# Four blocks in one launch: the opening transposes of x moved into the first attention, and three cast slots for the quantisation in the first feed-forward

### Which function is being tuned?

```python
def _L0_attn_ref(x, W_qkv, W_out, s):            # 32 query heads, 8 key heads, head size 64
    q, k, v = jnp.split(x @ W_qkv, (NQ * HD, (NQ + NKV) * HD), axis=-1)
    q = _apply_rope(q...); k = _apply_rope(k...)  # rotations
    attn = jnp.where(mask, -jnp.inf, einsum(q, k) * sm_scale)
    w = softmax(concatenate([attn, sink]))[..., :-1]
    return einsum(w, v).reshape(B, L, NQ * HD) @ W_out

def _L0_ffn_ref(x, lut, gate_idx, up_idx, down_idx):   # weights are lut[idx], inner width 1376
    return (silu(x @ gate.T) * (x @ up.T)) @ down.T

def ternary_quant(w_fp32, g=64):                 # used by the last feed-forward
    w = w_fp32.astype(bfloat16); w_g = w.reshape(-1, g)
    scale = clip(mean(abs(w_g), axis=-1), 1e-08, None)
    w_hat = clip(round(w_g / scale), -1, 1) * scale
    return w + (w_hat - w)

x = layernorm(x + L0_attn(x)); x = layernorm(x + L0_ffn(x))
x = layernorm(x + L1_attn(x)); x = layernorm(x + L1_ffn(x))
```

### Which lines change?

The first stage goes away as a stage. Its loads, transposes, copies and subtractions move into the first attention's opening: batch 0 is transposed while the weights of the first head group are loaded, batch 1 after the first products of keys and of queries, batches 2 and 3 behind the rotations of both. Five PSUM banks take the transposes instead of two. The first queries are projected right after keys and values, into a bank of their own (S, bank 0), and rotated on VectorE in a buffer of their own (part of probs), while GpSimd rotates the keys. In the first feed-forward the casts get three slots; the scale of a step's second piece is read before the low part of h is made; h takes silu's place in memory, and so the next silu waits for the low part of h.

```diff
@@ -87,54 +87,6 @@
-def load_and_transpose(s, xT_hi, xT_lo):
...
@@ -197,6 +149,16 @@
...
+        x_in = [sem(f"b_x_in{b}") for b in range(B)]
+        xt_ready = sem("b_xt_ready")
+        xt_hi = sem("b_xt_hi")
+        xt_lo = sem("b_xt_lo")
+        first_cos = sem("b_first_cos")
+        first_sin = sem("b_first_sin")
+        first_r = sem("b_first_r")
+        first_hi = sem("b_first_hi")
+        first_lo = sem("b_first_lo")
...
@@ -247,6 +209,10 @@
         raw_w = raw[:].rearrange("p (k n) -> p k n", k=KT)
         raw_o = raw[:, 0:NPAIR * D].rearrange("p (k n) -> p k n", k=NPAIR)
         W_FIRST, W_REST = slice(0, WFIRST), slice(WFIRST, GW)
+        first_x, first_s = probs[:, 0, 0, :], probs[:, 0, 1, :]
+        first_h, first_l = pT[0][:, 0, :], pT[1][:, 0, :]
+        turn_banks = [s.T[:, 0, :], s.T[:, 1, :], s.S[:, 1, :], s.S[:, 2, :], s.S[:, 3, :]]
+        nturn = len(turn_banks)
         @block.sync
         def _(sp):
@@ -298,15 +264,27 @@
                 stand(s, sp)
                 stack_queries(NBLOCK * u + 4, 0)
+            def load_x(b):
+                sp.dma_start(s.x[:, QT * b:QT * (b + 1), :],
+                             s.x_d[b].rearrange("(t p) d -> p t d", p=P)).then_inc(x_in[b], 16)
+
+            sp.dma_start(s.ident[:], s.ident_d).then_inc(ident_in, 16)
+            load_x(0)
             sp.dma_start(raw_w, s.wqkv_d[0]).then_inc(raw_in, 16)
+            sp.dma_start(rope_x[:, 0:2 * P], s.window_d).then_inc(const_in, 16)
             sp.dma_start(cos[:], s.cos_d).then_inc(const_in, 16)
             sp.dma_start(sin[:], s.sin_d).then_inc(const_in, 16)
             sp.dma_start(sink[:], s.sink_d).then_inc(const_in, 16)
             sp.dma_start(lut[:], s.lut_d).then_inc(const_in, 16)
-            sp.dma_start(rope_x[:, 0:2 * P], s.window_d).then_inc(const_in, 16)
+            for b in range(1, B):
+                load_x(b)
             sp.dma_start(idx[:], s.idx_d[0]).then_inc(idx_in, 16)
             stack_keys(0, 0)
-            stack_queries(1, 0)
+            lo, hi = slice(0, HD), slice(HD, P)
+            sp.wait_ge(first_lo, 1)
+            for to, of in ((qs[lo, 0, :], first_h[lo, :]), (qs[hi, 0, :], first_l[lo, :]),
+                           (qs[lo, 1, :], first_h[hi, :]), (qs[hi, 1, :], first_l[hi, :])):
+                sp.dma_start(to.bitcast(F32), of.bitcast(F32)).then_inc(stacked, 16)
             for b in range(B):
                 unit(0, b, b > 0, True)
             for g in range(1, NKV):
@@ -319,6 +297,23 @@
         @block.tensor
         def _(pe):
+            def turn_x(b, tiles=range(KT)):
+                if tiles[0] == 0:
+                    pe.wait_ge(x_in[b], 16)
+                for kt in tiles:
+                    n = KT * b + kt
+                    if n >= nturn:
+                        pe.wait_ge(xt_lo, n - nturn + 1)
+                    for t in range(QT):
+                        last = nc.tensor.transpose(turn_banks[n % nturn][:, P * t:P * (t + 1)],
+                                                   s.x[:, QT * b + t, P * kt:P * (kt + 1)], s.ident[:])
+                    last.then_inc(xt_ready, 1)
+
+            def project_first():
+                cols = slice(COLS["q0"], COLS["q0"] + P)
+                return mm3(nc, s.S[:, 0, :], [(wq[0][:, i, cols], wq[1][:, i, cols]) for i in range(KT)],
+                           [(xT_hi[:, i, 0:L], xT_lo[:, i, 0:L]) for i in range(KT)])
+
             def project(name, b, first, last):
                 cols = slice(COLS[name], COLS[name] + P)
@@ -355,8 +350,6 @@
                         pe.wait_ge(o_norm, 2 * u - 1)
                     if b == 0 and before:
                         pe.wait_ge(raw_lo, 3 * g + 1)
-                    if not before:
-                        pe.wait_ge(rope_in, 2)
                     project("q1", b, 0, 6)
                 if st == 1 and this:
                     pe.wait_ge(rope_in, NBLOCK * u + 3)
@@ -483,13 +476,20 @@
                     if late:
                         values(g, b, st, before)
-            pe.wait_ge(window_cast, 2)
+            pe.wait_ge(ident_in, 16)
+            turn_x(0)
             pe.wait_ge(raw_lo, 1)
+            pe.wait_ge(xt_lo, KT)
             project("kv", 0, 0, 12)
+            project_first().then_inc(rope_m, 1)
+            turn_x(1)
             pe.wait_ge(rope_in, 1)
             transpose_v()
+            for b in range(2, B):
+                turn_x(b)
+            pe.wait_ge(window_cast, 2)
             pe.wait_ge(v_done, 1)
-            project("q0", 0, 0, 12)
+            pe.wait_ge(xt_lo, KT * B)
             for b in range(B):
                 unit(0, b, b > 0, True)
             for g in range(1, NKV):
@@ -604,12 +604,13 @@
                         if b == 0:
                             weight_rest(3 * g + 2, raw_o, wo[0][:], wo[1][:])
+            weight_rest(1, raw_w, wq[0][:], wq[1][:])
             pool.wait_ge(const_in, 16 * 5)
-            weight_rest(1, raw_w, wq[0][:], wq[1][:])
             rotate(0, slice(0, HD))
             rope_rest(0, slice(0, HD))
-            rotate(1, slice(0, P))
-            rope_rest(1, slice(0, P))
+            pool.wait_ge(rope_lo, 1)
+            for count in (rope_cos, rope_sin, rope_r, rope_lo):
+                pool.sem_inc(count, 1)
             pool.wait_ge(lut_diff, 1)
             for b in range(B):
                 unit(0, b, b > 0, True)
@@ -736,14 +737,30 @@
                         act.wait_ge(rope_m, NBLOCK * u + 3)
                         weight_split(2 * g + 3, raw_w[:, :, W_REST], wq[0][:, :, W_REST])
+            def turned_high(b, tiles=range(KT)):
+                for kt in tiles:
+                    n = KT * b + kt
+                    act.wait_ge(xt_ready, n + 1)
+                    nc.scalar.copy(xT_hi[:, kt, L * b:L * (b + 1)], turn_banks[n % nturn]).then_inc(xt_hi, 1)
+
+            turned_high(0, (0, 1))
             weight_split(1, raw_w, wq[0][:])
+            turned_high(0, (2, 3))
             act.wait_ge(const_in, 16 * 5)
             nc.scalar.copy(window[:], rope_x[:, 0:2 * P]).then_inc(window_cast, 1)
             nc.scalar.copy(ident_bf[:], s.ident[:]).then_inc(window_cast, 1)
+            act.wait_ge(window_cast, 2)
             rope_evacuate(0, None)
+            act.wait_ge(rope_m, 2)
+            nc.scalar.copy(first_x, s.S[:, 0, :]).then_inc(rope_in, 1)
+            turned_high(1)
             rope_split(0, slice(0, HD))
-            rope_evacuate(1, 1)
-            rope_split(1, slice(0, P))
+            act.wait_ge(rope_hi, 1)
+            act.sem_inc(rope_hi, 1)
+            act.wait_ge(first_r, 1)
+            nc.scalar.copy(first_h, first_x).then_inc(first_hi, 1)
+            for b in range(2, B):
+                turned_high(b)
             for b in range(B):
                 unit(0, b, b > 0, True)
             for g in range(1, NKV):
@@ -881,12 +898,34 @@
                         select(u, 5)
                         take_bit0(u + 1, b + 1)
+            def turned_low(b, tiles=range(KT)):
+                for kt in tiles:
+                    n = KT * b + kt
+                    cols = slice(L * b, L * (b + 1))
+                    dve.wait_ge(xt_hi, n + 1)
+                    nc.vector.tensor_tensor(xT_lo[:, kt, cols], turn_banks[n % nturn], xT_hi[:, kt, cols].bitcast(F32),
+                                            ALU.subtract).then_inc(xt_lo, 1)
+
+            turned_low(0)
+            rope_swap(0, slice(0, HD))
+            dve.wait_ge(rope_in, 2)
             dve.wait_ge(const_in, 16 * 5)
+            stand(s, dve)
+            nc.vector.stream_shuffle(first_s, first_x, SWAP16).then_inc(rope_sh, 1)
+            nc.vector.tensor_tensor(first_x, first_x, cos[:], ALU.mult).then_inc(first_cos, 1)
+            dve.wait_ge(rope_sh, 2)
+            nc.vector.tensor_tensor(first_s, first_s, sin[:], ALU.mult).then_inc(first_sin, 1)
+            dve.wait_ge(first_cos, 1)
+            dve.wait_ge(first_sin, 1)
+            nc.vector.tensor_tensor(first_x, first_x, first_s, ALU.add).then_inc(first_r, 1)
+            turned_low(1)
+            v_split(0, 0)
+            dve.wait_ge(first_hi, 1)
+            nc.vector.tensor_tensor(first_l, first_x, first_h.bitcast(F32), ALU.subtract).then_inc(first_lo, 1)
+            for b in range(2, B):
+                turned_low(b)
             pairs = lut[:].rearrange("p (j two) -> p j two", two=2)
             nc.vector.tensor_tensor(lut_step[:], pairs[:, :, 1], pairs[:, :, 0], ALU.subtract).then_inc(lut_diff, 1)
-            rope_swap(0, slice(0, HD))
-            v_split(0, 0)
-            rope_swap(1, slice(0, P))
             take_bit0(0, 0)
             for b in range(B):
                 unit(0, b, b > 0, True)
@@ -1010,6 +1049,7 @@
 AHEAD = 3
+Q_SLOTS = 3
 THREE = (1, 5, 8)
 D_QUIET = 2
 PIECES_PER = [2 + (n % IT in THREE) for n in range(B * IT - D_QUIET)]
@@ -1035,11 +1075,10 @@
         wq_part = sb("d_wq_part", [P, WQ_COLS])
```

(64 more changed lines are left out.)

### What does the profiler show before the change?

The page is one execution under the profiler, slowest core; times in us unless marked ns, Lnnn a source line. Parts: engine busy times, 40 slices in busy tenths (PEclk is TensorE's granted clock), DMA queues, the critical chain, the costliest instruction groups (busy, mean ns, idle before and its releaser), DMA issues. The chain is left out here.

```text
span 2678.2 us, 37510 instructions
## 1 busy us (share of the span) xinstructions
PE 2465.7 (92%) x12364; PEld 1913.1 (71%) x12364; DVE 1972.1 (74%) x3273; ACT 1567.1 (59%) x3725; POOL 1271.9 (47%) x1109
## 2 busy tenths in 40 slices
PE   4899999999999999999968899996899997899997
PEld 3677777777777777777756677775777786687886
DVE  2888889888888888888867778875677666434544
ACT  2777777777777777777753333332676664532331
POOL 2777777767767777677652201001121120345443
PEclk7999999999999999999998999997999999899999
DMA  3222222222222222222222222212332330200000
GB/s 113 64 52 60 68 54 70 51 57 64 60 64 56 61 63 64 56 52 72 56 86 88 79 65 67 64 51 82 71 78 52 69 72 20 72 18 16 16 1 32
DMA packets 109899, 157.79 MB, mean 59 GB/s; under 512 B 15120, under 2 KB 55568, under 8 KB 109200
## 3 DMA queue, kind: packets, MB, share of 16 engines
q1 hardware_dynamic: 109712, 155.47, 21.6%
HBM read 59.86 MB, written 19.01 MB: 29 GB/s over the span
## 5 line engine op out<-in xcount | busy, mean ns | idle before, releaser
L832 DVE TENSOR_TENSOR b_pT_lo<-T,b_pT_hi 128x512 fp32r<-128x512 f32 x512 | 329.1, 684 | 66.3 <-ACT b_pT_hi L707 63.8
L783 DVE TENSOR_REDUCE b_mx<-S 128x2 f32<-128x1024 f32 x256 | 312.2, 1219 | 63.6 <-PE S L438 63.6
L676 ACT ACTIVATE b_probs<-S,b_nm 128x512 f32<-128x512 f32 x512 | 351.0, 699 | 0.0
L707 ACT CAST b_pT_hi<-T 128x512 fp32r<-128x512 f32 x512 | 274.3, 587 | 41.1 <-PE T L452 38.0
L452 PE MATMUL T<-ident,b_probs 128*128 128x128 f32 x2048 | 270.3, 275 | 21.3 <-ACT b_probs L676 18.5
L452 PEld LDWEIGHTS T<-ident,b_probs 128*128 128x128 f32 x2048 | 235.5, 141 | 74.7 <-ACT b_probs L676 48.8
L469 PE MATMUL O<-b_pT_hi,b_v 128*128 128x512 f32 x512 | 214.8, 419 | 14.6 <-DVE b_pT_lo L832 13.2
L504 POOL TENSOR_TENSOR b_rope_x<-b_rope_x,b_cos 128x512 f32<-128x512 f32 (+1 forms) x98 | 162.9, 1662 | 128.0 <-DVE b_rope_s L811 127.9
L469 PE MATMUL O<-b_pT_lo,b_v 128*128 128x512 f32 x512 | 201.6, 394 | 0.0
L438 PE MATMUL S<-b_kl,b_qs 128*128 128x512 f32 x512 | 181.8, 436 | 0.0
L329 PE MATMUL M<-xT_hi,b_wq_hi 128*128 128x512 f32 x392 | 163.8, 418 | 15.0 <-POOL b_wq_lo L555 11.8
(11 more groups left out here) (255 smaller groups left out, 7170.9 us busy)
## 6 DMA issues: line engine op xcount, KB each, us to landing
b_qs<-b_rope_h SPq DMA_DIRECT2D x130, 128.0 KB, 2.3
b_qs<-b_rope_l SPq DMA_DIRECT2D x130, 128.0 KB, 2.3
d_q_raw<-in_w_ternary SPq DMA_DIRECT2D x96, 128.0 KB, 2.2
b_idx<-in_idx SPq DMA_DIRECT2D x33, 260.0 KB, 2.7
b_kh<-b_rope_h SPq DMA_DIRECT2D x66, 128.0 KB, 2.3
b_kl<-b_rope_l SPq DMA_DIRECT2D x66, 128.0 KB, 2.3
w<-b_wsel SPq DMA_DIRECT2D x32, 260.0 KB, 2.0
e_kh<-e_hi SPq DMA_DIRECT2D x64, 128.0 KB, 2.4
```

What stands on the lines that cost most here:

```text
L676: last = nc.scalar.activation(probs[:, h % 2, t, :], s.S[:, 2 * ((st - 1) % 2) + i, :], ACT.Exp, bias=nm[:, h % 2, t:t + 1], scale=SCALE, ...
L707: nc.scalar.copy(pT[0][:, i, :], s.T[:, i, :]).then_inc(t_hi, 1)
L783: nc.vector.reduce_max(mx[:, st % 2, :], s.S[:, 2 * (st % 2):2 * (st % 2) + 2, :], AX.X).then_inc(mx_done, 1)
L832: nc.vector.tensor_tensor(pT[1][:, i, :], s.T[:, i, :], pT[0][:, i, :].bitcast(F32), ALU.subtract).then_inc(t_lo, 1)
```

### How fast was the old version?

| | |
|---|---|
| time, median of 3 runs | 2679.62 us (2678.33 to 2682.93) |
| the profiled execution's own time, and its span | 2679.94 us, 2678.2 us |
| busy share TensorE, VectorE, ScalarE, GpSimd | 92%, 74%, 59%, 47% |
| TensorE in the first of 40 slices, and its granted clock there | 0.4, 0.7 |

### Faster or slower?

Run time went down by 1.6%.

The changed kernel takes 2638.91 us (median of four runs, 2637.22 to 2639.30) against 2680.32 us before (2678.33 to 2682.93): a ratio of 0.9844, 95% interval 0.9827 to 0.9861. The forecast was 2650 us, 2642 to 2660 us.

A forecast was written before the change was run, and what follows sets the result against it. The prediction took a chain of latencies to bound the opening and TensorE the first feed-forward. Gains of 21.5 us (opening) and 8.5 us (quantisation) summed to 30 us off 2680.32 us, giving 2650 us, range 2642 to 2660 us.

The forecast's parts named there:

- the quantisation: First feed-forward: with the second scale read earlier and a third slot, 8.5 of TensorE's 12.4 us of waits go.
- The weights are ready 20.8 us earlier: Opening: weights issued right behind batch 0 of x, their preparation ending near 14.6 us instead of 35.4 us.
- From there to the first scores still 23 us: Opening, weights ready to first scores: 23 us against 23.8 us before; scores near 37.5 us, 21.5 us gained.
- The way to be slower: First feed-forward: silu waits for h's low part; 44 steps held 1.1 us lose 48 us, time 2706 us; slower 0.02.
- the sum: Whole kernel: the opening's 21.5 us and the quantisation's 8.5 us together, 30 us gained.

### Why the forecast of the direction was right and the size wrong

The main causes, outright: 21.5 us of the 41 us are the opening, in which the weights no longer wait for a closed stage of transposes, so that the first scores start at 37.8 us instead of 59.2 us; and 18.4 us are the first feed-forward (418.2 us from the first silu to the next stage before, 399.8 us after), by the third cast slot. With the opening alone the first scores came 21.6 us earlier than in the trace before and the feed-forward stayed at 407 us from first to last silu; with the feed-forward alone behind the old opening that stretch took 387 us, and with the third slot but the scale read late, 387.9 us. What failed in the forecast is one term, the 8.5 us that it gave the quantisation.

- **The weights are ready 20.8 us earlier: right, in part by luck.** The step put the end of the weights' preparation near 14.6 us. The first product started at 14.39 us, released by GpSimd's low part of the weights. But the step's time for the weights to be in, 9.5 us, does not follow from what it names: x there at 6.95 us and 4.5 us more make 11.5 us. In the trace after, the weights were issued at 1.69 us and landed 7.0 us later, and the cast started at 9.36 us, directly behind ScalarE's copies of two tiles of x and with no wait of its own for the load.

- **From there to the first scores still 23 us: right, at 23.4 us.** The forecast set the rotation of queries beside keys against twelve subtractions of x and half of a query projection that now lie in that path. It did not add the two sides up; that they nearly cancel was a judgement, and the runs bear it out. With the queries made in turn again the path took 27.8 us, and with all transposes moved ahead of the first product it took 19.1 us, but the scores then started at 42.9 us. Each of the two is worth 4 to 5 us while the other is in place, and with either one undone the scores still start at 42 to 43 us against 59 us, 16 to 17 us of the gain. Both undone together was not run, so what the early loads, the missing barrier and the five banks give by themselves is not shown.

- **The quantisation gives 8.5 us: wrong, this is the term that was mis-sized.** The stretch from the first silu to the next stage became 18.4 us shorter. The step failed in three places. First, it took TensorE's waits from a window that began at 1480 us, while the stage's first batch had begun at 1419 us: the whole stage had 19.8 us of waits for a scale and 3.0 us for the low part of the weights, 22.8 us and not 12.4 us, and 14.4 us of them went. The share that the step counted on, 8.5 of 12.4 us, would have given 15.6 us of 22.8 us (an estimate), close to that. Second, it put a change of TensorE's busy time at nothing. TensorE's idle time in the stage fell from 25.6 us to 11.4 us (stretch less busy time, two stretches); the other 4.2 us are shorter busy time: 2.1 us in the first batch, where the granted clock rose from 0.94 to 0.97, and 2.1 us in the other three, where it is 1.00 in both traces. Why the latter is so stays open. Third, it took the third slot as a help in reading scales on time. What the slot does is open a ring: ScalarE waited for VectorE to free a slot (151.6 us in total before, 39.8 us after), its silu stood behind those casts, and VectorE waited for that silu (20.2 us before, 0.5 us after). With the third slot, and the scale read late as before, the stretch from first to last silu took 387.9 us against 407.1 us; with the early scale on two slots it took 397.1 us, and VectorE still waited 20.2 us for silu. The two are not added up: with both it took 388.6 us.

- **The way to be slower, that silu is held by the low part of h: did not happen.** The forecast saw 48 us lost if each of the 44 steps were held by 1.1 us. After the change all of the silus' waits ended with TensorE, 57.8 us in all, and none with the low part of h; from the second batch on most steps took 8.6 to 8.8 us from silu to silu.

- **What the sum did not have.** The feed-forward's start took 26.0 us instead of 23.5 us, because TensorE ran its first products at the lower of its two clocks there. The stages behind the feed-forward took 837.3 us instead of 841.1 us with the same code. In six further kernels that differ only ahead of those stages they took 835.7 to 838.9 us; the trace before is the longest of all. The second attention by itself took 436.8 us before and 433.8 us after, and 432.3 to 437.3 us in the six, with 437.3 us where only the opening is new. That these 3.8 us are chance in the one trace before is likely but not shown. The opening's own gain is not the same everywhere either: in the trace with only the feed-forward new, the old opening took 62.8 us and not 59.2 us.

### What carries over to other kernels?

When a buffer slot ties two engines in a ring (one casts into a slot that the other has to free, and what the second needs next stands behind that cast in the first one's order), look at the waits of every engine of the ring to find the cause, and price it by the waits of the engine that bounds the stage. Here ScalarE waited 151.6 us and VectorE 20.2 us, but the stage became 18.4 us shorter, of which 14.4 us were TensorE's waits. Take those waits over the whole stage, its first steps above all, because weights are still being prepared there: the whole stage had 22.8 us, the window chosen had 12.4 us. And issue loads ahead of a barrier that they do not need: the first product came 21.1 us earlier here. The work that then moves behind them has to be put where an engine is waiting; with the transposes or the queries not so placed, 5.1 or 4.4 us of the 21.5 us went back.

### What did the runs show of the hardware that was not expected?

**A VectorE operation of 0.4 us took as long as a GpSimd operation that ran beside it.** In the first batch of the feed-forward GpSimd makes a low part of the weights in each step. In the trace after:

```profile
1455.77 3.50 POOL L1227 TENSOR_TENSOR ffn_lo<-ffn_lo,ffn_hi 128x1536 fp32r<-128x1536 f32 x1 [8.31 <-ACT ffn_hi L1247]
1455.92 3.63 DVE L1297 SCALAR_TENSOR_TENSOR d_q_t<-d_q_scale,d_q_abs 128x256 bf16<-128x256 bf16 x1
```

The same VectorE line takes 0.42 us elsewhere. Over the first batch such operations cost VectorE some 23 us more than the medians of their lines before, and some 24 us after, so this is not what the change gained. It may be part of why that batch's steps are still 10.0 us on average (from the second to the eleventh silu) where most later ones take 8.6 to 8.8 us; no run shows that. The Trainium skill, "SBUF — State Buffer", section "Who interferes with whom", says that a VectorE instruction with two SBUF inputs contends with a GpSimd instruction that reads SBUF, and that the pair of ports is locked rather than shared. The trace agrees: the operation, with two inputs in SBUF, ended 0.28 us after GpSimd's.

**The same products after the same preparation ran at either clock.** At the start of the feed-forward TensorE stands nearly idle for some 16 us, transposes four tiles, and starts the gate products. Before (stretch and its us, busy us of the engines, granted clock, DMA share, GB/s):

```profile
1410.00:1415.80 5.80, 3.81 (x16) 2.99 (x16) 2.77 (x4) 3.09 (x5) 0.00 (x0) 0.64 0.01 4
1415.80:1418.70 2.90, 2.88 (x12) 2.36 (x13) 0.00 (x0) 0.54 (x1) 0.00 (x0) 1.00 0.03 6
```

After:

```profile
1388.60:1394.50 5.90, 3.91 (x16) 3.00 (x16) 2.76 (x4) 3.07 (x5) 0.00 (x0) 0.50 0.00 0
1394.50:1400.00 5.50, 5.47 (x13) 4.31 (x14) 0.00 (x0) 0.56 (x1) 0.00 (x0) 0.50 0.01 3
```

Before, the clock was at its lower level (0.50, 1.2 GHz) from 1410 to 1414 us and rose to its upper level (1.00, 2.4 GHz) near the end of the transposes, and twelve products took 2.9 us; after, it stayed at the lower level through all of them, and they took 5.3 us. In this stretch the programs are the same on TensorE, so some 2.4 us of a difference between two traces can be the clock alone.
